# The tail of a graph-attention and expert kernel: softmax in two parts, a root on ScalarE, late chunks as three parts summed by TensorE

## The chip, the cores and the metric

The kernel runs on one core of a Trainium2 chip. Its time is the device time in microseconds of one execution; three runs of it are shown, and one more execution was profiled. In the profile, PE is TensorE's matmul, PEld its weight load, DVE is VectorE, ACT is ScalarE, POOL is GpSimd and SP is SyncE, which issues most of the DMAs. Times inside the profile count from the first instruction of the span.

## The reference, cut to what matters

Four images of 128 channels and 32x32 positions are 4096 tokens of 128 values. A first layer adds a convolution-like mixing inside each image; its normalized result `x` then goes through a graph attention that only serves to choose experts, and through the experts:

```python
h = (x_flat @ W_gat).reshape(M, HEADS, NUM_EXPERTS)          # 4 heads x 4 experts
e = leaky_relu(a_src[src] + a_dst[dst], 0.2)                 # per edge, and one loop per token
ee = exp(e - segment_max(e, dst)[dst])
alpha = ee / (segment_sum(ee, dst)[dst] + 1e-16)
agg = segment_sum(h[src] * alpha[:, :, None], dst) + b_gat
scores = layernorm(agg, ln_gamma, ln_beta).mean(over heads)  # 4 scores per token
topk_s, topk_i = top_k(scores, 2);  w = softmax(topk_s)
out = sum over experts of gate[:, e] * (gelu(x @ W1[e] + b1[e]) @ W2[e] + b2[e])
```

Source indices beyond the 4096 tokens are clipped to the last token, targets beyond it are dropped, so that most of the edges that count come from the last token (the "hot" source). The few others are "cold".

## The kernel before

**Data and stages.** The 4096 tokens are 32 tiles of 128 (tile `t`, position on the partitions) and 8 chunks `j` of 512. The first part of the span makes the first layer chunk by chunk and, on VectorE, picks the cold edges out of the list. Then POOL gathers the features of the cold sources by 128 indirect DMAs, 32 for each of four groups of eight tiles, while TensorE and ScalarE compute all experts of all chunks into `Y` (hidden layer with Gelu, second product) and VectorE counts the hot edges with one-hot products.

**The attention per part.** The tiles are handled in three parts: part 0 is tiles 0 to 15 (chunks 0 to 3), part 1 is tiles 16 to 23 (chunks 4 and 5), part 2 is tiles 24 to 31 (chunks 6 and 7, `LATE`). For a group of gathers, `relayout` on ScalarE orders them by feature, `logits` on VectorE adds the target's term, `weights` on ScalarE takes Exp, `sums` on VectorE reduces over the edges. The last group goes in two halves (`relayout_last`, `logits_last`, `weights_last`, `sums_last` of 1 and then of 0); half 0 takes the last twelve gathers. Then for a part `i`:

- `shares(i)`: the maximum over loop (`t_self`), hot source (`t_hot`) and cold edges; three differences to it. `finish_exp(i)` on ScalarE takes Exp of all three.
- `scores(i)`: hot share times hot count, denominator, its reciprocal, weighted sum of the three features (`agg`), layernorm. The inverse root is a bit trick and three Newton steps on VectorE. `finish_gate(i)` on ScalarE takes Exp of the four scores.
- `ranks(i)`: a score is ranked by comparing it with the three others, ties going to the lower index (masks `below`, `above`).
- `gates(i)`: keeps ranks below 1.5 and divides by the sum; it raises `s_gate`.

**Mixing.** Each token's four expert outputs are scaled by its gates into a buffer `acc` (five buffers, chunk `j` uses `j % 5`), and TensorE adds them up and transposes them at once: products with the identity, accumulated in PSUM. Chunks 0 to 3 are scaled by ScalarE alone (`scale_early`, four activations for each of the four tiles), chunks 4 and 5 half by ScalarE (`scale`) and half by POOL, 16 operations each. Chunks 6 and 7: ScalarE scales expert 0, POOL expert 1, and `mix` on VectorE waits for both and adds experts 2 and 3 in place, eight small operations per chunk, so that TensorE sums two parts. `store(j)` on VectorE adds the residual and hands the chunk to SP, which writes the outputs in the order of chunks.

**Order.** Each engine runs its instructions in the order of the program, by hand. On VectorE the end is: `logits_last(0)`, `shares(2)`, `store(2)`, `sums_last(0)`, `store(3)`, `scores(2)`, `store(4)`, `store(5)`, `ranks(2)`, `gates(2)`, both mixes, `store(6)`, `store(7)`. On ScalarE, behind `weights_last(1)`: `scale_early` from the last tile of chunk 1 through the first of chunk 3, `relayout_last(0)`, two more tiles, `weights_last(0)`, `finish_exp(2)`, the last tile, `scale(4)`, `scale(5)`, `finish_gate(2)`, `scale(6)`, `scale(7)`. TensorE takes the chunks from 0 to 7. `step` counts an operation of VectorE; `chain` also waits for its end.

Of the kernel before, what the change touches and what calls it, by code (L numbers as in the profile page):

```python
# [5 lines left out]
ALU = mybir.AluOpType  # L6
# [99 lines left out]
def build(nc, x, conv_w, conv_b, w_gat, att_src, att_dst, b_gat, ln_gamma, ln_beta, w1, b1, w2, b2, edges, out):  # L106
    ctx = ExitStack()
    with ctx:
# [140 lines left out]
        t_self, t_hot, t_cold, t_den, t_inv, t_max = (th[:, i] for i in range(6))  # L249
# [86 lines left out]
        s_gate = sem("gates_ready")  # L336
        s_mixe = sem("early_scaled_by_act")
# [296 lines left out]
        def _(pe):  # L634
# [182 lines left out]
            for j in range(J):  # L817
                n = EXPERTS if j in EARLY else len(scaled_by(True, j) + scaled_by(False, j))
                if j in EARLY:
                    pe.wait_ge(s_mixe, j + 1)  # L820
                elif j in LATE:
                    pe.wait_ge(s_mixv, LATE.index(j) + 1)
                else:
                    pe.wait_ge(s_mixa, j - len(EARLY) + 1)
                    pe.wait_ge(s_mixp, j - len(EARLY) + 1)
                if j == 2:
                    pe.wait_ge(s_Y, T)
                for q in range(QT):
                    for i in range(n):
                        last = mm(bank[MIX_BANKS[j]][:, q * P:(q + 1) * P], acc[j % ACCS][:, i, q, :], ident[:, :], start=(i == 0), stop=(i == n - 1))  # L830
                last.then_inc(s_tr, 1)

        @block.scalar
        def _(act):
# [208 lines left out]
            with act.If(full):  # L1043
                with act.Fori(0, T * HEADS) as i:
                    act.wait_ge(s_dl, i + 1)
                    A(d_z, d_z, ACT.Exp).then_inc(s_de, 1)
            finish_exp(0)
# [40 lines left out]
            finish_gate(2)  # L1088
# [4 lines left out]
        def _(dve):  # L1093
# [535 lines left out]
            def shares(i):  # L1629

                ts, n = part_of(i)
                v_self, v_hot, v_cold, v_max = (a[:, ts, :] for a in (t_self, t_hot, t_cold, t_max))
                chain(V.tensor_tensor(v_max, v_max, by_target(mb, ts), ALU.max))
                step(V.tensor_tensor(v_self, v_self, v_max, ALU.subtract))
                step(V.tensor_tensor(v_hot, v_hot, v_max, ALU.subtract))
                V.tensor_tensor(v_cold, by_target(mb, ts), v_max, ALU.subtract).then_inc(s_fl, 1)
                dve.wait_ge(s_d, done[0])

            def scores(i):

                ts, n = part_of(i)
                v_self, v_hot, v_cold, v_den, v_inv = (a[:, ts, :] for a in (t_self, t_hot, t_cold, t_den, t_inv))
# [3 lines left out]
                step(V.tensor_tensor(v_hot, v_hot, nhot[:, ts].unsqueeze(2).to_broadcast([P, n, HEADS]), ALU.mult))  # L1646
                chain(V.tensor_tensor(v_den, v_cold, by_target(denb, ts), ALU.mult))
                chain(V.tensor_tensor(v_den, v_den, v_self, ALU.add))
                chain(V.scalar_tensor_tensor(v_den, v_hot, EPS_DEN, v_den, ALU.add, ALU.add))
                step(V.reciprocal(v_inv, v_den))  # L1650
                step(V.tensor_tensor(he(v_agg), he(F[:, ts, 0:HE]), by_head(v_self), ALU.mult))
                chain(V.tensor_tensor(he(v_agg2), he(row(hotf[:, 0:HE], n)), by_head(v_hot), ALU.mult))
                chain(V.tensor_tensor(v_agg, v_agg, v_agg2, ALU.add))
                chain(V.tensor_tensor(he(v_agg2), he(by_target(numb, ts)), by_head(v_cold), ALU.mult))
# [8 lines left out]
                chain(V.tensor_reduce(s1, v_agg2, AX.X, ALU.add))  # L1663
                chain(V.tensor_scalar(s1, s1, 1.0 / HE, EPS_LN, ALU.mult, ALU.add))

                i1, i2 = s1.bitcast(I32), s2.bitcast(I32)
                chain(V.tensor_scalar(i2, i1, 1, None, ALU.logical_shift_right))
                chain(V.tensor_scalar(i2, i2, -1.0, RSQRT_GUESS, ALU.mult, ALU.add))

                step(V.tensor_tensor(v_agg, v_agg, row(lng, n), ALU.mult))  # L1670
                for k in range(NEWTON):
                    chain(V.tensor_tensor(s0, s2, s2, ALU.mult))
                    if k == 0:
                        step(V.tensor_reduce(v_sc, v_agg.rearrange("p t (h e) -> p t e h", e=EXPERTS), AX.X, ALU.add))
                    chain(V.scalar_tensor_tensor(s0, s0, -0.5, s1, ALU.mult, ALU.mult))
                    chain(V.scalar_tensor_tensor(s2, s0, 1.5, s2, ALU.add, ALU.mult))
# [7 lines left out]
            def ranks(i):  # L1684

                ts, n = part_of(i)
                v_agg, v_agg2, v_sc, v_rank = (a[:, ts, :] for a in (agg, agg2, sc, rank))
                s_own = v_sc.unsqueeze(3).to_broadcast([P, n, EXPERTS, EXPERTS])
                s_oth = v_sc.unsqueeze(2).to_broadcast([P, n, EXPERTS, EXPERTS])
                a4, b4 = he(v_agg), he(v_agg2)  # L1690
                step(V.tensor_tensor(a4, s_oth, s_own, ALU.is_ge))
                chain(V.tensor_tensor(b4, s_oth, s_own, ALU.is_gt))
                step(V.tensor_tensor(a4, a4, below[:, :, :].unsqueeze(1).to_broadcast([P, n, EXPERTS, EXPERTS]), ALU.mult))
                chain(V.tensor_tensor(b4, b4, above[:, :, :].unsqueeze(1).to_broadcast([P, n, EXPERTS, EXPERTS]), ALU.mult))
                chain(V.tensor_tensor(a4, a4, b4, ALU.add))
                chain(V.tensor_reduce(v_rank, a4, AX.X, ALU.add))
# [73 lines left out]
            def mix(j):  # L1770

                dve.wait_ge(s_mixa, j - len(EARLY) + 1)
                dve.wait_ge(s_mixp, j - len(EARLY) + 1)
                for q in range(QT):
                    for e in range(EXPERTS // 2):
                        t, e2 = QT * j + q, EXPERTS // 2 + e
                        a = acc[j % ACCS][:, e, q, :]
                        last = V.scalar_tensor_tensor(a, Y[:, t, e2 * C:(e2 + 1) * C], gate[:, t, e2:e2 + 1], a, ALU.mult, ALU.add)  # L1778
                last.then_inc(s_mixv, 1)

            shares(0)
            scores(0)
# [20 lines left out]
            store(2)  # L1803
# [35 lines left out]
```

## Time and profile before

| what | value |
|---|---|
| three runs | 388.86, 390.96, 391.32 us (median 390.96) |
| the profiled execution | 389.52 us, its span 387.8 us |
| busy: PE, DVE, ACT, POOL | 343.9, 318.3, 229.7, 203.2 us |
| mean granted TensorE clock | 0.964 |
| chain that ended last: POOL at L596 (gathers) | 34% of the span |

The page says how long each engine was busy, and follows the work that ended last back from the end of the span. A share of busy time is an average over stages that have different limits; the stage in which a change lies has to be read by itself, from the timelines of the engines there and from the chain of waits.

### The profile page before, as it was taken

Reading aid. Unit: us, or ns where it says so; the run is one execution under the profiler, and the core shown is the slowest. Engines: PE = TensorE matmul, PEld = TensorE weight load, DVE = VectorE, ACT = ScalarE, POOL = GpSimd, SP = SyncE. Lnnn points to the kernel's source line nnn. Section 1 sums busy time; section 2 is a strip of 40 time slices with the busy share of each in tenths; the row PEclk is TensorE's granted clock in tenths of the full one; section 3 lists DMA queues with packets and bytes.
Section 4 is the critical chain, followed back from the end, with each engine's and each line's share of the span. In section 5 each row is a group of like instructions: output and inputs, shape, how many; then the busy total and the mean of one; then the engine's idle time right before and its main releaser. Section 6 shows DMA issues by size and latency. Waiting matters only on the chain.

```text
span 387.8 us, 6669 instructions
## 1 busy us (share of the span) xinstructions
PE 343.9 (89%) x2034; PEld 231.2 (60%) x2034; DVE 318.3 (82%) x1377; ACT 229.7 (59%) x462; POOL 203.2 (52%) x227
## 2 busy tenths in 40 slices
PE   4989899999999999979999979996999769867906
PEld 2735365656565654446688557855957445766906
DVE  0599999999996999979976997997667648797873
ACT  3567668686868676643511457243536589988320
POOL 3213163636333332015777777877777777777020
PEclk9899999999999999999999999999899969989976
DMA  6950000000065000030111111110114111212011
GB/s 210 413 154 3 0 3 0 1 3 0 3 106 66 3 0 0 2 32 10 8 9 9 9 7 9 9 9 7 11 9 9 8 8 8 12 8 82 30 54 54
DMA packets 14522, 13.38 MB, mean 34 GB/s; under 512 B 8715, under 2 KB 12563, under 8 KB 14102
## 3 DMA queue, kind: packets, MB, share of 16 engines
q1 hardware_dynamic: 10390, 11.64, 10.7%
q0 software_dynamic: 4096, 1.32, 6.4%
q8 instruction: 15, 0.25, 0.3%
q14 instruction: 21, 0.17, 0.2%
HBM read 10.42 MB, written 2.52 MB: 33 GB/s over the span
## 4 chain that ended last, share of the span: by engine, by line
DVE 37%; POOL 36%; issue 16%; PE 6%; DMA 4%; ACT 1%; POOLq 0%; SPq 0%; DVEq 0%
POOL G L596 34%; DVE work L1178 6%; DVE work L1174 6%; DVE work L1116 6%; DVE work L1112 5%; DVE half_k L1112 2%; DVE work L1234 2%; POOL work L630 2%; PE bank L830 2%; DMA work<-cold_d 1%; DVE work L1367 1%; PE bank L646 1%; DVE work L1226 1%; PE bank L661 1%; DMA x_sb<-in_x 1%
## 5 line engine op out<-in xcount | busy, mean ns | idle before, releaser
L596 POOL DMA_INDIRECT G<-feat_d,slot_s x128 | 133.5, 1043 | 46.6 <-issue 38.7
L952 ACT ACTIVATE hid<-bank,b_sb 128x512 f32<-128x512 f32 x64 | 42.7, 691 | 61.5 <-PE bank L703 61.4
L703 PE MATMUL bank<-xc,w_sb 128*128 128x512 f32 (+1 forms) x128 | 62.8, 618 | 10.0 <-ACT hid L952 10.0
L715 PEld LDWEIGHTS bank<-w_sb,hid 128*128 128x128 f32 x512 | 62.8, 198 | 13.8 <-issue 9.6
L759 PE MATMUL bank<-work 128*128 128x512 f32 x128 | 66.4, 601 | 3.2 <-POOL work L537 1.6
L715 PE MATMUL bank<-w_sb,hid 128*128 128x128 f32 x512 | 64.7, 283 | 3.0 <-ACT hid L952 3.0
L916 ACT ACTIVATE work<-bank 128x512 f32<-128x512 f32 x64 | 38.3, 600 | 19.1 <-PE bank L751 18.2
L830 PE MATMUL bank<-ident,work 128*128 128x128 f32 x224 | 30.4, 304 | 15.8 <-DVE work L1778 9.7
L703 PEld LDWEIGHTS bank<-xc,w_sb 128*128 128x128 f32 x128 | 21.8, 194 | 32.8 <-ACT hid L952 21.2
L921 ACT ACTIVATE work<-work 128x512 f32<-128x512 f32 x64 | 40.1, 628 | 0.0
L830 PEld LDWEIGHTS bank<-ident,work 128*128 128x128 f32 x224 | 29.7, 219 | 16.3 <-DVE work L1778 9.9
L1335 DVE TENSOR_SCALAR work<-both_b 128x264 bf16<-128x264 bf16 x192 | 33.3, 350 | 6.9 <-PE bank L725 6.1
L1341 DVE TENSOR_SCALAR work<-both_b 128x264 bf16<-128x264 bf16 x192 | 33.2, 348 | 0.8
L759 PEld LDWEIGHTS bank<-work 128*128 128x128 f32 x128 | 22.0, 189 | 18.4 <-issue 11.2
L543 POOL TENSOR_TENSOR hid<-xc,G 128x512 f32<-128x512 f32 x6 | 7.7, 1284 | 45.5 <-ACT G L881 45.5
L1174 DVE MAX8 work<-work 128x8 f32<-128x128 f32 x128 | 29.5, 278 | 0.0
L1178 DVE MATCH_REPLACE8 work<-work 128x128 f32<-128x128 f32 x96 | 25.7, 274 | 0.0
L751 PE MATMUL bank<-work 128*128 128x512 f16 x64 | 24.2, 379 | 0.0
L750 PE MATMUL bank<-work 128*128 128x512 f16 x64 | 24.2, 379 | 0.0
L749 PE MATMUL bank<-work 128*128 128x512 f16 x64 | 24.2, 379 | 0.0
L1112 DVE MAX8 work<-work 128x8 f32<-128x192 f32 (+3 forms) x76 | 23.6, 349 | 0.6
L725 PE MATMUL bank<-work 128*128 128x128 bf16 x396 | 23.6, 220 | 0.4 <-DVE work L1341 0.4
(226 smaller groups left out, 575.5 us busy)
## 6 DMA issues: line engine op xcount, KB each, us to landing
work<-in_L_ffn_edge_index SPq DMA_DIRECT2D x2, 2048.0 KB, 14.4
x_sb<-in_x SPq DMA_DIRECT2D x4, 512.0 KB, 15.2
G<-feat_d,slot_s POOLq DMA_INDIRECT x128, 2.9
out<-x_sb SPq DMA_DIRECT2D x8, 256.0 KB, 2.0
work<-cold_d SPq DMA_DIRECT2D x8, 192.0 KB, 4.8
w_sb<-in_L_ffn_W SPq DMA_DIRECT2D x1, 512.0 KB
w_sb<-in_L_ffn_W SPq DMA_DIRECT2D x2, 256.0 KB
feat_d<-F SPq DMA_DIRECT2D x1, 280.0 KB, 6.9
```

The costliest lines, as they stand in the source:

```text
L596: pool.indirect_dma_start(out=G[:, g * S + i, :], out_offset=None, in_=feat_d[:, :], in_offset=bass.IndirectOffsetOnAxis(ap=slot_s[:, g, i ...
L703: mm(bank[f][:, :], w1_sb[:, e, f * P:(f + 1) * P], xc[:, bass.ds(j * CH, CH)], start=True, stop=True).then_inc(s_hid, 1)
L715: last = mm(bank[2 + q][:, (e - 1) * C:e * C], hid[:, (e - 1) % 2, f, q * P:(q + 1) * P], w2_sb[:, e - 1, f, :], start=False, stop=(e == E ...
L759: mm(bank[B_OUT + k2 % 2][:, :], tT[:, b * MT + m2, :], sim2[:, (i - LAG) % 4, :], start=(m2 == 0), stop=(m2 == MT - 1)).then_inc(s_out, 1)
L830: last = mm(bank[MIX_BANKS[j]][:, q * P:(q + 1) * P], acc[j % ACCS][:, i, q, :], ident[:, :], start=(i == 0), stop=(i == n - 1))
L916: A(relu_b[:, i % 2, :], bank[i % 2][:, :], ACT.Relu, scale=1.0 / UNIT ** 2).then_inc(s_relu, 1)
L921: A(sim2[:, (i - 1) % 4, :], relu_b[:, (i - 1) % 2, :], ACT.Square).then_inc(s_R, 1)
L952: A(hid[:, e % 2, f, :], bank[f][:, :], ACT.Gelu, bias=b1_sb[:, e, f:f + 1]).then_inc(s_gelu, 1)
L1112: at[n] = step(V.max(outs[n][:, TAKE * r:TAKE * (r + 1)], values[n]))
L1174: at[n] = step(V.max(outs[n], chunks[n]))
L1178: at[n] = step(V.match_replace(chunks[n], outs[n], chunks[n], -2 * EMPTY))
L1335: pause(j, V.tensor_scalar(plane(oh_lo, j), values(lo_b, r), float(j), None, ALU.is_equal))
```

## The change

It does six things. (1) The softmax is made in two parts: for all tiles at once, ahead of part 0, Exp of loop and hot source is taken against the maximum of those two alone, and their weighted features and weights are added up; each part then only rescales them by Exp of the difference to the full maximum. (2) For part 2 alone the inverse root is a Sqrt on ScalarE (`last_std`, placed between `scale(5)` and `finish_gate(2)`) and a reciprocal on VectorE. (3) `ranks` compares for equality and for greater into one doubled tile, masks one half and reduces once. (4) `mix` no longer adds to what the others made: it scales experts 2 and 3 of a whole chunk with two operations and adds them into one; TensorE sums three parts. (5) On ScalarE, `relayout_last(0)` stands two tiles after the start of chunk 2 instead of behind the first of chunk 3, and `weights_last(0)` and `finish_exp(2)` ahead of all of chunk 3. (6) `store(2)` to `store(5)` stand behind the mixes.

```diff
+            def own_exp():
+                act.wait_ge(s_ownl, 1)
+                A(th[:, 0:2], th[:, 0:2], ACT.Exp).then_inc(s_owne, 1)
...
-                A(th[:, 0:3, ts, :], th[:, 0:3, ts, :], ACT.Exp).then_inc(s_fe, 1)
+                A(th[:, 2:4, ts, :], th[:, 2:4, ts, :], ACT.Exp).then_inc(s_fe, 1)
...
+            def last_std():
+                ts = slice(*PARTS_OF[2])
+                act.wait_ge(s_lastvar, 1)
+                A(st[0][:, ts], st[1][:, ts], ACT.Sqrt, bias=eps_t[:, :], scale=1.0 / HE).then_inc(s_laststd, 1)
...
             scale_early(2, 1)
+            relayout_last(0)
             scale_early(2, 2)
             scale_early(2, 3)
+            weights_last(0)
+            finish_exp(2)
             scale_early(3, 0)
-            relayout_last(0)
             scale_early(3, 1)
             scale_early(3, 2)
-            weights_last(0)
-            finish_exp(2)
             scale_early(3, 3)
             scale(4)
             scale(5)
+            last_std()
             finish_gate(2)
...
-                chain(V.tensor_tensor(v_max, v_max, by_target(mb, ts), ALU.max))
-                step(V.tensor_tensor(v_self, v_self, v_max, ALU.subtract))
-                step(V.tensor_tensor(v_hot, v_hot, v_max, ALU.subtract))
-                V.tensor_tensor(v_cold, by_target(mb, ts), v_max, ALU.subtract).then_inc(s_fl, 1)
+                chain(V.tensor_tensor(v_den, v_max, by_target(mb, ts), ALU.max))
+                step(V.tensor_tensor(v_max, v_max, v_den, ALU.subtract))
+                V.tensor_tensor(v_cold, by_target(mb, ts), v_den, ALU.subtract).then_inc(s_fl, 1)
...
+                step(V.tensor_tensor(v_den, v_cold, by_target(denb, ts), ALU.mult))
+                step(V.tensor_tensor(v_self, v_self, v_max, ALU.mult))
+                step(V.tensor_tensor(he(v_agg), he(v_agg), by_head(v_max), ALU.mult))
+                step(V.tensor_tensor(he(v_agg2), he(by_target(numb, ts)), by_head(v_cold), ALU.mult))
+                dve.wait_ge(s_d, done[0] - 2)
+                chain(V.scalar_tensor_tensor(v_den, v_self, EPS_DEN, v_den, ALU.add, ALU.add))
                 step(V.reciprocal(v_inv, v_den))
...
+                if i == 2:
+                    V.tensor_reduce(s1, v_agg2, AX.X, ALU.add).then_inc(s_lastvar, 1)
+                    chain(V.tensor_tensor(v_agg, v_agg, row(lng, n), ALU.mult))
+                    step(V.tensor_reduce(v_sc, v_agg.rearrange("p t (h e) -> p t e h", e=EXPERTS), AX.X, ALU.add))
+                    dve.wait_ge(s_laststd, 1)
+                    chain(V.reciprocal(s2, s0))
...
+                step(V.tensor_tensor(a4, s_oth, s_own, ALU.is_equal))
+                step(V.tensor_tensor(b4, s_oth, s_own, ALU.is_gt))
+                dve.wait_ge(s_d, done[0])
+                chain(V.tensor_tensor(a4, a4, below[:, :, :].unsqueeze(1).to_broadcast([P, n, EXPERTS, EXPERTS]), ALU.mult))
+                chain(V.tensor_reduce(v_rank, both, AX.X, ALU.add))
...
             def mix(j):
-                dve.wait_ge(s_mixa, j - len(EARLY) + 1)
-                dve.wait_ge(s_mixp, j - len(EARLY) + 1)
...
+                dve.wait_ge(s_tr, j - ACCS + 1)
+                ts = slice(QT * j, QT * (j + 1))
+                for e in range(EXPERTS // 2, EXPERTS):
+                    step(V.tensor_tensor(acc[j % ACCS][:, e], Y[:, ts, e * C:(e + 1) * C],
+                                         gate[:, ts, e:e + 1].to_broadcast([P, QT, C]), ALU.mult))
+                dve.wait_ge(s_d, done[0])
+                V.tensor_tensor(acc[j % ACCS][:, 2], acc[j % ACCS][:, 2], acc[j % ACCS][:, 3], ALU.add).then_inc(s_mixv, 1)
...
+            step(V.tensor_tensor(t_hot, t_hot, t_max, ALU.subtract))
+            V.tensor_tensor(t_self, t_self, t_max, ALU.subtract).then_inc(s_ownl, 1)
             shares(0)
+            dve.wait_ge(s_owne, 1)
+            step(V.tensor_tensor(he(agg), he(F[:, :, 0:HE]), by_head(t_self), ALU.mult))
+            chain(V.tensor_tensor(t_hot, t_hot, nhot[:, :].unsqueeze(2).to_broadcast([P, T, HEADS]), ALU.mult))
+            step(V.tensor_tensor(t_self, t_self, t_hot, ALU.add))
+            chain(V.tensor_tensor(he(agg2), he(row(hotf[:, 0:HE], T)), by_head(t_hot), ALU.mult))
+            chain(V.tensor_tensor(agg, agg, agg2, ALU.add))
             scores(0)
...
             shares(2)
-            store(2)
             sums_last(0)
...
-            store(3)
             scores(2)
-            store(4)
-            store(5)
             ranks(2)
             gates(2)
+            dve.wait_ge(s_gate, 3)
             for j in LATE:
                 mix(j)
-            for j in LATE:
+            for j in range(2, J):
                 store(j)
```

On TensorE, the sum over `i` of a late chunk runs over three parts instead of two, and a late chunk waits for ScalarE, POOL and `mix`.

## Rows read from the trace of the kernel before

**Rows 1.** Chain of waits, end of the span: start us, us, what.

```profile
349.36 6.75 POOL work L630 x16
356.11 17.74 issue
...
378.03 6.61 PE bank L830 x32
...
384.66 0.69 DVE x_sb L1607
```

**Rows 2.** The tile G from 335 to 360 us: its gathers, and their landing.

```profile
L596 POOL DMA_INDIRECT G<-feat_d,slot_s x12: 940/944/1070, 334.5 to 348.4; - x12
...
DMA to landing us min/median/max: 2.3/2.5/3.3
```

**Rows 3.** VectorE's timeline, tail: start us, us, instruction [idle before <-releaser].

```profile
351.98 0.61 DVE L1460 TENSOR_TENSOR zl<-by_feat,AD 128x320 f32<-128x320 f32 x1 [0.23 <-ACT by_feat L960]
...
355.73 0.67 DVE L1607 TENSOR_TENSOR x_sb<-x_sb,bank 128x512 f32<-128x512 f32 x1
356.32 0.47 DVE L1473 TENSOR_REDUCE denb<-zl 128x16 f32<-128x320 f32 x1
...
361.22 0.69 DVE L1607 TENSOR_TENSOR x_sb<-x_sb,bank 128x512 f32<-128x512 f32 x1 [0.74 <-PE bank L830]
361.82 0.18 DVE L1646 TENSOR_TENSOR th<-th,nhot 128x32 f32<-128x32 f32 x1
...
364.41 0.29 DVE L1656 TENSOR_TENSOR work<-work,th 128x128 f32<-128x128 f32 x1
...
366.04 0.29 DVE L1663 TENSOR_REDUCE st<-work 128x8 f32<-128x128 f32 x1
...
369.26 0.19 DVE L1677 TENSOR_TENSOR sc<-sc,st 128x32 f32<-128x32 f32 x1
...
370.04 1.28 DVE L1607 TENSOR_TENSOR x_sb<-x_sb,bank 128x512 f32<-128x512 f32 x2
371.24 0.28 DVE L1691 TENSOR_TENSOR work<-sc 128x128 f32<-128x128 f32 x1
...
372.93 0.19 DVE L1704 SCALAR_TENSOR_TENSOR gate<-th,gate 128x32 f32<-128x32 f32 x1
...
375.43 4.65 DVE L1778 SCALAR_TENSOR_TENSOR work<-work,gate 128x128 f32<-128x128 f32 x16 [1.62 <-POOL work L630]
```

**Rows 4.** ScalarE's timeline, 329 us to the end.

```profile
329.47 1.28 ACT L999 ACT_TABLE_LOAD   x1
330.77 0.28 ACT L999 ACTIVATE th<-th 128x96 f32<-128x96 f32 x1
...
344.24 7.11 ACT L986 ACTIVATE work<-work,gate 128x128 f32<-128x128 f32 x24
351.25 0.63 ACT L960 ACTIVATE by_feat<-G 128x240 f32<-128x240 f32 x1
...
357.19 4.77 ACT L1015 ACTIVATE work<-work,gate 128x128 f32<-128x128 f32 x16
370.16 0.23 ACT L1004 ACTIVATE gate<-gate 128x32 f32<-128x32 f32 x1 [8.19 <-DVE gate L1682]
```

**Rows 5.** VectorE's timeline, two earlier operations.

```profile
175.28 0.68 DVE L1349 TENSOR_TENSOR prod<-F,adst 128x512 f32<-128x512 f32 x1
...
311.24 0.89 DVE L1444 TENSOR_TENSOR zl<-by_feat,AD 128x320 f32<-128x320 f32 x2 [3.58 <-ACT by_feat L960]
```

**Rows 6.** Stretches: us; PE, PEld, DVE, ACT, POOL busy; PEclk, DMA share, GB/s.

```profile
346.00:350.90 4.90, 4.90 (x32) 4.90 (x31) 3.19 (x7) 4.90 (x18) 4.26 (x8) 0.65 0.23 59
350.90:354.60 3.70, 3.70 (x34) 3.51 (x32) 3.17 (x6) 3.33 (x11) 3.70 (x9) 1.00 0.20 75
...
357.30:368.40 11.10, 10.98 (x96) 10.79 (x96) 9.57 (x34) 4.66 (x16) 0.00 (x0) 1.00 0.13 48
```

**Rows 7.** The same view, while two output chunks are written.

```profile
371.50:373.10 1.60, 0.00 (x0) 0.00 (x0) 1.46 (x7) 0.00 (x0) 0.00 (x0) 1.00 0.88 328
```

More of the change, by code:

```diff
@@ L248, in build @@
         th = sb("th", [P, 6 * T * HEADS])[:, :].rearrange("p (i t h) -> p i t h", i=6, h=HEADS)
-        t_self, t_hot, t_cold, t_den, t_inv, t_max = (th[:, i] for i in range(6))
+        t_self, t_hot, t_max, t_cold, t_den, t_inv = (th[:, i] for i in range(6))
         rank = t_inv
@@ L336, in build @@
         s_gate = sem("gates_ready")
+        s_ownl, s_owne = sem("own_logits_ready"), sem("own_exp_done")
+        s_lastvar, s_laststd = sem("last_variance_ready"), sem("last_deviation_ready")
         s_mixe = sem("early_scaled_by_act")
@@ L825, in _ @@
                     pe.wait_ge(s_mixp, j - len(EARLY) + 1)
+                if j in LATE:
+                    pe.wait_ge(s_mixv, LATE.index(j) + 1)
                 if j == 2:
@@ L1046, in _ @@
                     A(d_z, d_z, ACT.Exp).then_inc(s_de, 1)
+            own_exp()
             finish_exp(0)
@@ L1631, in shares @@
                 ts, n = part_of(i)
-                v_self, v_hot, v_cold, v_max = (a[:, ts, :] for a in (t_self, t_hot, t_cold, t_max))
-                chain(V.tensor_tensor(v_max, v_max, by_target(mb, ts), ALU.max))
-                step(V.tensor_tensor(v_self, v_self, v_max, ALU.subtract))
-                step(V.tensor_tensor(v_hot, v_hot, v_max, ALU.subtract))
-                V.tensor_tensor(v_cold, by_target(mb, ts), v_max, ALU.subtract).then_inc(s_fl, 1)
+                v_cold, v_max, v_den = (a[:, ts, :] for a in (t_cold, t_max, t_den))
+                chain(V.tensor_tensor(v_den, v_max, by_target(mb, ts), ALU.max))
+                step(V.tensor_tensor(v_max, v_max, v_den, ALU.subtract))
+                V.tensor_tensor(v_cold, by_target(mb, ts), v_den, ALU.subtract).then_inc(s_fl, 1)
                 dve.wait_ge(s_d, done[0])
@@ L1641, in scores @@
                 ts, n = part_of(i)
-                v_self, v_hot, v_cold, v_den, v_inv = (a[:, ts, :] for a in (t_self, t_hot, t_cold, t_den, t_inv))
+                v_self, v_max, v_cold, v_den, v_inv = (a[:, ts, :] for a in (t_self, t_max, t_cold, t_den, t_inv))
                 v_agg, v_agg2, v_sc, v_gate = (a[:, ts, :] for a in (agg, agg2, sc, gate))
@@ L1662, in scores @@
                 chain(V.tensor_tensor(v_agg2, v_agg, v_agg, ALU.mult))
[L1663 to L1676, printed above, removed]
+                if i == 2:
[4 more added lines that the diff above has]
+                    chain(V.reciprocal(s2, s0))
+                else:
+                    chain(V.tensor_reduce(s1, v_agg2, AX.X, ALU.add))
+                    chain(V.tensor_scalar(s1, s1, 1.0 / HE, EPS_LN, ALU.mult, ALU.add))
+                    i1, i2 = s1.bitcast(I32), s2.bitcast(I32)
+                    chain(V.tensor_scalar(i2, i1, 1, None, ALU.logical_shift_right))
+                    chain(V.tensor_scalar(i2, i2, -1.0, RSQRT_GUESS, ALU.mult, ALU.add))
+                    step(V.tensor_tensor(v_agg, v_agg, row(lng, n), ALU.mult))
+                    for k in range(NEWTON):
+                        chain(V.tensor_tensor(s0, s2, s2, ALU.mult))
+                        if k == 0:
+                            step(V.tensor_reduce(v_sc, v_agg.rearrange("p t (h e) -> p t e h", e=EXPERTS), AX.X, ALU.add))
+                        chain(V.scalar_tensor_tensor(s0, s0, -0.5, s1, ALU.mult, ALU.mult))
+                        chain(V.scalar_tensor_tensor(s2, s0, 1.5, s2, ALU.add, ALU.mult))
@@ L1686, in ranks @@
                 ts, n = part_of(i)
-                v_agg, v_agg2, v_sc, v_rank = (a[:, ts, :] for a in (agg, agg2, sc, rank))
+                v_sc, v_rank = (a[:, ts, :] for a in (sc, rank))
                 s_own = v_sc.unsqueeze(3).to_broadcast([P, n, EXPERTS, EXPERTS])
                 s_oth = v_sc.unsqueeze(2).to_broadcast([P, n, EXPERTS, EXPERTS])
[L1690 to L1696, printed above, removed]
+                both = prod[:, :, :, :].rearrange("p u e n -> p (u e n)")[:, 0:n * 2 * HE].rearrange("p (t e i) -> p t e i", e=EXPERTS, i=2 * EXPERTS)
+                a4, b4 = both[:, :, :, 0:EXPERTS], both[:, :, :, EXPERTS:]
+                step(V.tensor_tensor(a4, s_oth, s_own, ALU.is_equal))
[3 more added lines that the diff above has]
+                chain(V.tensor_reduce(v_rank, both, AX.X, ALU.add))
             def gates(i):
@@ L1770, in mix @@
             def mix(j):
-                dve.wait_ge(s_mixa, j - len(EARLY) + 1)
-                dve.wait_ge(s_mixp, j - len(EARLY) + 1)
[L1774 to L1779, printed above, removed]
-            shares(0)
+                dve.wait_ge(s_tr, j - ACCS + 1)
[5 more added lines that the diff above has]
+                V.tensor_tensor(acc[j % ACCS][:, 2], acc[j % ACCS][:, 2], acc[j % ACCS][:, 3], ALU.add).then_inc(s_mixv, 1)
+            dve.wait_ge(s_d, done[0])
+            step(V.tensor_tensor(t_hot, t_hot, t_max, ALU.subtract))
+            V.tensor_tensor(t_self, t_self, t_max, ALU.subtract).then_inc(s_ownl, 1)
+            shares(0)
+            dve.wait_ge(s_owne, 1)
[4 more added lines that the diff above has]
+            chain(V.tensor_tensor(agg, agg, agg2, ALU.add))
             scores(0)
```

12 lines of the change are left out of this document (1 added, 11 removed).

## The prediction, made before the change was run

> **What bounds the kernel now.** I read the chain of waits first. Its long middle is POOL issuing gathers; in the tail [rows 1] POOL scales chunks 4 and 5 for 6.75 us, and then comes 17.74 us under "issue". That label hides another engine: POOL stands in front of its next scaling until 373.85, and the only thing that scaling needs is the gate of part 2. The gather tile [rows 2] gives the start of the tail: the last of the issues begins at 348.4 and a gather lands 2.3 to 3.3 us later, so about 350.9. The VectorE timeline [rows 3] shows what fills the tail: logits of the last half at 351.98, store(2) at 355.73, sums from 356.32, store(3) at 361.22 after 0.74 us of waiting for PE, scores from 361.82, two more stores at 370.04, ranks at 371.24, gates at 372.93, and the mixes at 375.43. Then PE needs 6.61 us for chunks 6 and 7, and store(7) at 384.66 is followed by the last write; the span ends at 387.8. ScalarE [rows 4] is not the bound: it waits 8.19 us before the last gate's Exp. So two lines divide the kernel: nothing before 350.9 can shorten it, as no gather is touched, and the 36.9 us behind it are VectorE's chain and then PE's.
>
> **Before the last landing.** VectorE gains two subtractions, and five operations over all 32 token tiles at once (512 elements: 0.68 us a piece [rows 5], less for the narrow ones, together about 2.6 us); scores(0) and ranks(0) lose about 1.3 and 0.5 (the 1.0 and 0.4 worked out below for part 2, at twice the width). Net +0.8 us in part 0, and a new wait for the Exp in front of the wide operations and of scores(0). Cover: VectorE stands idle 3.58 us before the next logits [rows 5]; were that gone, the 0.8 would fall on logits(2), still 20 us ahead of the last landing. ScalarE gains one Exp of about 0.4 us (0.23 for 32 elements, 0.28 for 96 [rows 4]), behind a table load that it needed anyway. In part 1 VectorE saves about 1.4 us, so chunk 1's products finish sooner and store(1) no longer holds up the last logits. What the moved VectorE work does to the gathers is not shown; single gathers range from 940 to 1070 ns [rows 2], so I bound it at 0.5 us to either side and take 0.
>
> **ScalarE's new order.** relayout_last(0) moves ahead of twelve scalings. Before it ran at 351.25 [rows 4], straight behind the 24 scalings from 344.24, 0.296 us each. Now twelve precede it, ScalarE arrives by 347.8 at the latest and waits for the landing at 350.9. Gain for VectorE: 0.35 us. The price: twelve scalings, 3.55 us, now lie behind it. Behind the waiting instruction are queued all of ScalarE's remaining scalings, and PE waits for those. From 351.4: eight scalings to 353.8; the Exp of the last half, whose logits are ready at 351.6 + 2.8 = 354.4, to 354.9; the share Exp to 355.5; then 32 scalings of 0.298 us (16 took 4.77 [rows 4]) to 365.1. Only then comes last_std.
>
> **VectorE's chain.** The terms, each against [rows 3]:
> - relayout earlier: -0.35.
> - store(2) leaves: 356.32 - 355.73 = -0.6; shares has one operation less: -0.15.
> - sums take 4.16, so they ended at 360.48 and scores began at 361.82; without store(3) a branch and a wait remain, 0.3: -1.0.
> - first part of scores: ten operations in 361.82 to 364.41 (2.59) become seven, four of them not waiting for each other: 1.6, bounds 1.4 to 1.8: -1.0.
>
> The variance reduction thus starts at 366.04 - 3.1 = 362.95. The root by Newton steps took from there to 369.26, 3.22 us. VectorE alone would now need about 1.05 (reduction, product and second reduction meanwhile, one reciprocal). But it waits for ScalarE: free at 365.1, a table load of 1.28 to 366.4, the root as long as the Exp of that size (0.23 [rows 4]), 0.1 to wake VectorE: 366.7. So a new wait of about 2.8 us stands in front of the reciprocal, and behind it ranks, gates, mixes and all six stores; ScalarE, POOL, PE and the output queue wait for those in turn. Bounds: 0 if ScalarE were free in time, 2.8 as its order stands; I take 2.8. From 366.7 reciprocal and four short operations reach ranks at 367.75 (they took 0.8 after the root before). Stores 4 and 5 no longer stand there: -1.2. Ranks took 1.69; four operations, the last reduction twice as wide (0.42, between the 0.28 of 128 elements and the 0.68 of 512), make 1.3. The gate's Exp needs its own table again, 366.6 + 1.28 + 0.23 = 368.1, beside ranks. Gates, 0.9 us as before, end at 369.95 instead of 373.8: -3.85.
>
> The load itself: in [rows 4] it took 1.28 us and the Exp began 0.02 after its end, so I take 1.28 for each of the two switches. The Trainium skill (ScalarE: Activation LUTs, What ACT_TABLE_LOAD costs) speaks against mixing exp and sqrt: it puts a switch of sets at about 2.66 us with a drain of about 1.38 behind the load. By that, the root would come 1.38 later and the gate's Exp 2.76, and the sum below would be some 1.8 us worse; the trace shows the load without the drain.
>
> **Mixes.** Before, sixteen small operations, 4.65 us, which began only when POOL was done, 1.62 us after the gate [rows 3]. Now per chunk two products of 512 elements and a sum, 0.6 + 0.68 + 0.68 = 1.95 us, beside ScalarE and POOL. The first eight operations before ran to 378.03, 2.6 us, partly beside POOL, the other eight 2.05; so I add 0.5 for the first chunk and 0.3 for the second. Ready: 372.4 and 374.7. Bounds: no contention, 372.0 and 373.9; the same share of 27% on all six operations, 372.5 and 374.9. The mixes' new waits, for the products of chunks 1 and 2, are long met.
>
> **PE.** Each late chunk has twelve products instead of eight. A product is two matmuls: 96 took 10.98 us where the granted clock was 1.00 (2.4 GHz) [rows 6], 0.114 each; the last 32, after PE had stood idle from 368.3, took 6.61, 0.207 each [rows 1]. At the low level the four more products would cost 8 x 0.207 = 1.65 us a chunk. But PE's idle stretch closes: chunk 2 is ready at 353.9 and takes at most 32 x 0.207 = 6.6 us, to 360.5; chunk 3 is ready at 360.3, chunks 4 and 5 follow at 3.65 us each to 371.4, and chunk 6 starts at 372.4. So I take the full clock: 24 x 0.114 = 2.75 a chunk, 375.2 and 377.95. Even with the root free, PE would run through from 360.4 and end at 376.9; that is set by where ScalarE's scalings lie.
>
> **End.** store(2) to store(5) now come after the mixes: four times 0.6 from 374.7, in PE's shadow; store(6) at 377.1, store(7) at 378.0. Six writes follow each other closely in the output queue; two such moved at 328 GB/s [rows 7], 0.8 us each, so chunk 7's waits about 0.3 for its forerunners. store to end was 387.8 - 385.35 = 2.4. Together 378.7 + 2.4 + 0.3 = 381.4: **6.4 us shorter**.
>
> **Rivals.**
> - *The root is not awaited or ends cheaply* (ScalarE through earlier, no contention): PE's own chain then sets the end, 376.9, and the span ends at 380.0: 7.8 us shorter, 382.6. For it: PE alone is nearly as late. Against: the order in ScalarE's queue is written out.
> - *Each switch costs twice its load* (1.28 more before the root, as much again before the gate's Exp, which then ends 0.4 behind ranks): gates end at 371.6, chunk 6 starts at 374.1, PE ends at 379.6, the span at 383.1: 4.7 us shorter, 385.7. Against: the 0.02 us of [rows 4]. The drain that the Trainium skill's page above states would be such a mechanism; nothing in these rows shows it.
> - *PE's clock stays low for long in the tail.* PE now rests ahead of chunk 2, whose last scalings lie behind the landing. In the old tail, too, it had idled and its clock fell: 0.65 on average in 346.0 to 350.9, and 1.00 in the stretch behind, while PE worked on [rows 6]. From 353.9 PE has 176 matmuls to do; were the first 97 of them at 0.207 (20 us), it would end at 353.9 + 20 + 79 x 0.114 = 382.9 and the span at 386.0: 1.8 us shorter, 388.6, within 1%.
> - *The same to the end: slower.* 176 x 0.207 = 36.4 us: PE ends at 390.3, the span at 393.4, 5.6 longer, 396.0. It turns slower where the low level holds over 24 us of the tail. For it: the last 32 matmuls of the old tail were nearly all at 0.207. Against: PE is fed from 353.9 on with breaks of at most about 1 us, and in [rows 6] it then ran at 1.00.
>
> **The numbers.** The profiled execution took 389.52 (span 387.8, 1.7 around it); it would become 383.1. The runs shown have their median at 390.96 and their mean at 390.4; from the mean 384.0, my prediction. About 1% of 390.96, 3.9 us, is what a measurement of this kernel tells from no change. Chances: forecast 0.69, first rival 0.08, dear switches 0.08, clock low for long 0.10, slower 0.05. Faster 0.85, same 0.10, slower 0.05. The range leaves the last two out: 381.2 (the first rival, 7.8 from the lowest run of 388.9) to 387.4 (dear switches, 1.3 over for mixes, gathers and the spread of the runs, and 0.4 for a chunk 3 at the low level in part).
>
> **What would show it.** ScalarE waits about 3 to 4 us before relayout_last(0); VectorE about 2.8 us before the reciprocal, with a table load ahead of the root on ScalarE; gates end near 370; PE's rows for chunks 6 and 7 at 0.114; no POOL wait in front of the mixes; the six writes end within 3 us of store(7). Wrong if PE shows 0.207 there, if the root comes before 365, or if the last gather lands elsewhere than 350.9 by over 1 us.

## The result, and the profile after

The changed kernel takes 388.28 us (median of 20 runs, 385.60 to 390.21), the kernel before 391.16 (20 runs, 388.86 to 394.38). The ratio is 0.9905 with a 95% interval of 0.9881 to 0.9929: 2.9 us shorter, a gain clear of the noise but just within the 1% that the prediction called no change. 6.4 were forecast, and the stated range ended at 387.4, below this time.

The profiled execution took 388.94 us (span 387.2). Its last gather landed at 353.35, before at 350.81. Rival C below asks how much of that is the change's doing; so that it does not mix with the tail, every time below is counted from the landing, called **L**. The end was at L + 36.97 before and L + 33.85 after; the forecast said L + 30.5 (381.4 - 350.9).

ScalarE's timeline after, from chunk 2 on (start us, us, instruction, idle before it and its releaser), answers to [rows 4]:

```profile
344.88 3.60 ACT L989 ACTIVATE work<-work,gate 128x128 f32<-128x128 f32 x12
353.37 0.62 ACT L963 ACTIVATE by_feat<-G 128x240 f32<-128x240 f32 x1 [4.90 <-DMA G<-feat_d,slot_s]
...
362.73 4.77 ACT L1027 ACTIVATE work<-work,gate 128x128 f32<-128x128 f32 x16
367.52 1.28 ACT L1016 ACT_TABLE_LOAD   x1
368.81 0.30 ACT L1016 ACTIVATE st<-st,eps_t 128x8 f32<-128x8 f32 x1
369.13 1.28 ACT L1011 ACT_TABLE_LOAD   x1
370.43 0.23 ACT L1011 ACTIVATE gate<-gate 128x32 f32<-128x32 f32 x1
372.38 2.45 ACT L1027 ACTIVATE work<-work,gate 128x128 f32<-128x128 f32 x8 [1.73 <-DVE gate L1727]
```

The relayout now waits for the landing, the twelve scalings lie behind it, and the root comes only after `scale(5)`. VectorE's timeline answers to [rows 3]:

```profile
354.09 0.83 DVE L1474 TENSOR_TENSOR zl<-by_feat,AD 128x320 f32<-128x320 f32 x1 [1.71 <-ACT by_feat L963]
...
362.30 0.21 DVE L1659 TENSOR_TENSOR th<-th,denb 128x32 f32<-128x32 f32 x1 [0.25 <-DVE numb L1498]
...
363.77 0.29 DVE L1667 TENSOR_TENSOR work<-work,th 128x128 f32<-128x128 f32 x1
...
365.39 0.29 DVE L1676 TENSOR_REDUCE st<-work 128x8 f32<-128x128 f32 x1
...
369.15 0.20 DVE L1680 RECIPROCAL st<-st 128x8 f32<-128x8 f32 x1 [2.85 <-ACT st L1016]
...
372.16 0.19 DVE L1727 TENSOR_TENSOR gate<-gate,st 128x32 f32<-128x32 f32 x1
372.38 1.29 DVE L1795 TENSOR_TENSOR work<-work,gate 128x512 f32<-128x512 f32 x2
373.71 0.69 DVE L1798 TENSOR_TENSOR work<-work 128x512 f32<-128x512 f32 x1
374.32 1.38 DVE L1795 TENSOR_TENSOR work<-work,gate 128x512 f32<-128x512 f32 x2
375.73 0.74 DVE L1798 TENSOR_TENSOR work<-work 128x512 f32<-128x512 f32 x1
376.40 2.47 DVE L1621 TENSOR_TENSOR x_sb<-x_sb,bank 128x512 f32<-128x512 f32 x4
```

Up to the gates this is the forecast: they end at 372.35, L + 19.00 (19.05 forecast, 23.00 before). The mixes start at once and are over in 4.1 us. But then see POOL and PE in the same stretch:

```profile
372.44 5.66 POOL L633 TENSOR_SCALAR work<-work,gate 128x128 f32<-128x128 f32 x8 [13.43 <-DVE gate L1727]
...
362.88 10.98 PE L833 MATMUL bank<-ident,work 128*128 128x128 f32 x96 [0.70 <-ACT work L989]
376.81 7.22 PE L833 MATMUL bank<-ident,work 128*128 128x128 f32 x48 [2.95 <-POOL work L633]
```

PE waits 2.95 us for POOL, not for a mix. The chain of waits (start us, us, what) says the same: POOL's scalings stand between the gates and PE.

```profile
359.01 13.39 issue
...
372.44 1.39 POOL work L633
373.83 1.33 POOLq L108
375.16 1.56 POOL work L633 x2
...
376.81 7.24 PE bank L833 x48
...
384.08 0.69 DVE x_sb L1621
```

POOL's eight late scalings, by line (ns minimum/median/maximum, first and last start), before:

```profile
L630 POOL TENSOR_SCALAR work<-work,gate x8: 372/372/400, 373.9 to 376.4; 128x128 f32<-128x128 f32 x8
```

and after:

```profile
L633 POOL TENSOR_SCALAR work<-work,gate x8: 369/584/1390, 372.4 to 377.7; 128x128 f32<-128x128 f32 x8
```

The operations are the same, but where they took 2.89 us together they now take 5.66: the first two 1390 and 1350 ns, the next two 800 each, the rest some 370. The long ones are those beside VectorE's mixes; the short ones lie beside its stores, which read one of their two inputs from PSUM.

### The profile page after: what moved, and what is told of

The parts are those of the page before. It is cut to its first block, busy times and chain, and to the rows that moved or that the text cites. A ratio compares the mean times of both kernels' runs of the same rounds, so it can differ in the third digit from the quotient of the medians.

```text
span 387.2 us, 6675 instructions
## 1 busy us (share of the span) xinstructions
PE 350.0 (90%) x2050; PEld 235.2 (61%) x2050; DVE 314.1 (81%) x1345; ACT 232.8 (60%) x466; POOL 207.8 (54%) x227
## 4 chain that ended last, share of the span: by engine, by line
POOL 37%; DVE 36%; issue 15%; PE 6%; DMA 4%; POOLq 1%; ACT 1%; SPq 0%; DVEq 0%
POOL G L599 35%; DVE work L1192 6%; DVE work L1188 6%; DVE work L1130 6%; DVE work L1126 5%; POOL work L633 3%; DVE half_k L1126 2%; DVE work L1248 2%; PE bank L833 2%; DVE work L1381 1%; DMA work<-cold_d 1%; PE bank L649 1%; DVE work L1240 1%; PE bank L657 1%; PE bank L664 1%
## 5 line engine op out<-in xcount | busy, mean ns | idle before, releaser
L599 POOL DMA_INDIRECT G<-feat_d,slot_s x128 | 134.9, 1054 | 46.4 <-issue 38.7
L706 PE MATMUL bank<-xc,w_sb 128*128 128x512 f32 (+1 forms) x128 | 65.1, 638 | 10.1 <-ACT hid L955 10.1
L706 PEld LDWEIGHTS bank<-xc,w_sb 128*128 128x128 f32 x128 | 22.6, 200 | 33.5 <-ACT hid L955 20.7
L833 PE MATMUL bank<-ident,work 128*128 128x128 f32 x240 | 33.2, 308 | 10.4 <-ACT work L989 7.4
L833 PEld LDWEIGHTS bank<-ident,work 128*128 128x128 f32 x240 | 32.4, 222 | 11.1 <-ACT work L989 8.0
```

The source lines that it names most:

```text
L599: pool.indirect_dma_start(out=G[:, g * S + i, :], out_offset=None, in_=feat_d[:, :], in_offset=bass.IndirectOffsetOnAxis(ap=slot_s[:, g, i ...
L706: mm(bank[f][:, :], w1_sb[:, e, f * P:(f + 1) * P], xc[:, bass.ds(j * CH, CH)], start=True, stop=True).then_inc(s_hid, 1)
```

## The experiments

Four explanations stand against each other. **Theory A**: the mixes of 512 elements, with two inputs in SBUF, keep POOL from SBUF; chunk 6 waits for POOL, and that costs 2 us, with the rest in PE's clock. **Rival B**: the root's place behind `scale(5)` is the loss, as the gates are late. **Rival C**: the new work in part 0 slows the gathers, so the landing moves. **Rival D**: what is lost is PE's clock alone. The expectation of each run names its own theories; their letters hold for that run alone (the "Theory B" of the first is D here). Each row of the table is one profiled execution, all numbers in us; "last products" are PE's busy time for chunks 6 and 7, with its matmuls in brackets, two to a product.

| kernel | gates' end − L | POOL's late eight | gates to chunk 6 | last products | end − L |
|---|---|---|---|---|---|
| before | 23.00 | 2.89 | 4.22 | 6.59 (32) | 36.97 |
| before again | 22.96 | 2.90 | 4.24 | 6.38 (32) | 36.73 |
| after | 19.00 | 5.66 | 4.47 | 7.22 (48) | 33.85 |
| after again | 18.94 | 5.66 | 4.46 | 5.60 (48) | 32.86 |
| late chunks without POOL | 18.83 | – | 2.53 | 5.62 (48) | 30.14 |
| ScalarE's old order | 15.87 | 5.66 | 4.46 | 5.60 (48) | 29.79 |
| no mixes | 20.66 | 2.82 | 2.88 | 5.52 (48) | 32.23 |
| Newton for part 2 | 19.93 | 5.67 | 4.46 | 7.22 (48) | 34.77 |
| old mixes | 18.92 | 2.90 | 4.33 | 4.12 (32) | 31.67 |
| mixes in pieces | 18.97 | 4.10 | 3.19 | 5.74 (48) | 31.33 |
| without POOL, old order | 18.29 | – | 3.33 | 5.52 (48) | 30.30 |
| the same, POOL waits | 15.83 | – | 3.09 | 5.52 (48) | 27.60 |

**ScalarE scales experts 0 and 1 of chunks 6 and 7, POOL none.**

```diff
             if j in LATE:
-                return (0,) if act_takes else (1,)
+                return (0, 1) if act_takes else ()
...
-            for j in range(len(EARLY), J):
+            for j in range(len(EARLY), LATE[0]):
                 pool.wait_ge(s_gate, ...)
...
```

PE's wait for POOL in chunks 6 and 7 goes with it.

> The changed kernel, but ScalarE scales experts 0 and 1 of chunks 6 and 7 and GpSimd neither. In the changed kernel the end came 33.85 us after the last gather's landing. Theory A (VectorE's two 512-wide products with two operands in SBUF hold GpSimd's scalings off, so GpSimd makes TensorE late): chunk 6 starts 2.5 us behind the gates instead of 4.5, chunk 7 by 5.2; no idle stretch over 1 us ahead of chunk 6, so its products at 0.114 us; end 30.2 us after the landing, about 384.6 us. Theory B (GpSimd is not what makes the late chunks late; the low clock of TensorE is): under 0.7 us gained, 387.6 to 388.6, products of chunk 6 still near 0.2 us.

Measured: 385.21 us, ratio to before 0.9813 [0.9766, 0.9860]. ScalarE's late scalings and PE:

```profile
369.99 4.79 ACT L1027 ACTIVATE work<-work,gate 128x128 f32<-128x128 f32 x16 [1.72 <-DVE gate L1727]
```

```profile
372.49 5.62 PE L833 MATMUL bank<-ident,work 128*128 128x128 f32 x48 [1.01 <-ACT work L1027]
```

ScalarE does twice its old work at 0.30 us a piece, beside the same mixes, and is not slowed. Chunk 6 starts 2.53 after the gates, where the forecast had 2.45, and the end lies at L + 30.14 (30.5 forecast). With POOL out of the late chunks the end is where the forecast had it. That chunk 6 starts so near to 2.45 is partly luck: PE waits here for ScalarE's eight scalings, about 2.4 us, while the mix that the forecast counted on took only 2.0. A holds.

**The mixes left out** (experts 2 and 3 are missing from chunks 6 and 7), all else as changed.

```diff
-                for e in range(EXPERTS // 2, EXPERTS):
-                    step(V.tensor_tensor(acc[j % ACCS][:, e], Y[...], gate[...], ALU.mult))
...
-                V.tensor_tensor(acc[j % ACCS][:, 2], ..., ALU.add).then_inc(s_mixv, 1)
+                V.sem_inc(s_mixv, 1)
```

> The changed kernel without the three operations of VectorE per late chunk; the third part that TensorE sums is left as it was, so experts 2 and 3 are missing from chunks 6 and 7. Theory A (those operations hold GpSimd off): GpSimd's eight scalings take 2.8 to 3.0 us together instead of 5.66, and TensorE starts chunk 6 about 1.6 us behind the gates. Theory B (GpSimd is slowed by something else, ScalarE's scalings or the writes): over 4 us.

Measured in a single profiled execution: 387.64 us. POOL's eight scalings by line:

```profile
L633 POOL TENSOR_SCALAR work<-work,gate x8: 372/381/388, 374.1 to 376.5; 128x128 f32<-128x128 f32 x8
```

Without VectorE's wide operations each takes its old time: they, and not the later hour or another transfer, hold POOL off. Chunk 6 started 2.88 after the gates, later than the 1.6 expected, because PE was still at chunk 5. The gates themselves came 1.7 late in this execution; the Newton experiment below says why.

**The same work in pieces of 128 elements.**

```diff
-                    step(V.tensor_tensor(acc[j % ACCS][:, e], Y[...], gate[...], ALU.mult))
+                    step(V.tensor_tensor(acc[j % ACCS][:, e, q, :], Y[...], gate[...], ALU.mult))
```

> The changed kernel, but VectorE mixes a late chunk in eight products and four sums of 128 elements instead of two and one of 512; the same elements. Theory A in the form that a wide operation keeps GpSimd out for all of its length: GpSimd's scalings wait for 128-element pieces only, eight take 3 to 4 us instead of 5.66, and VectorE's mixes get slower than the 1.95 us a chunk. If what counts is that VectorE's operations follow each other without a gap, whatever their size: still 5 us or more.

Measured in a single profiled execution: 387.19 us.

```profile
L633 POOL TENSOR_SCALAR work<-work,gate x8: 516/518/591, 373.2 to 376.7; 128x128 f32<-128x128 f32 x8
```

POOL gets in between the short operations and takes 4.10 for eight; nothing takes over 0.6. The price is on VectorE: a chunk's mix takes 3.0 and 2.9 instead of 2.0 and 2.2. So the length of VectorE's single operation matters, and not only that one follows the other.

**The old mixes in the changed kernel** (VectorE adds experts 2 and 3 in place, behind ScalarE and POOL; PE sums two parts).

```diff
-                dve.wait_ge(s_tr, j - ACCS + 1)
...
+                dve.wait_ge(s_mixa, j - len(EARLY) + 1)
+                dve.wait_ge(s_mixp, j - len(EARLY) + 1)
...
-                n = EXPERTS - 1 if j in LATE else EXPERTS
+                n = EXPERTS - 2 if j in LATE else EXPERTS
```

> The changed kernel with the old mixes: VectorE waits for ScalarE and GpSimd and adds experts 2 and 3 in place in sixteen operations, TensorE sums two parts. Theory A (the new mixes only moved the waiting to GpSimd, and TensorE has more to do): GpSimd's eight scalings take 2.9 us, chunk 6 starts 4.2 us behind the gates as now, TensorE needs 6.6 us or less instead of 7.2; the end comes 0 to 1 us sooner, 387.3 to 388.3 us. Rival (the new mixes did shorten the end): over 1 us later, above 389.3 us.

Measured: 386.75 us, ratio 0.9855 [0.9798, 0.9913].

```profile
370.41 2.90 POOL L633 TENSOR_SCALAR work<-work,gate 128x128 f32<-128x128 f32 x8 [14.01 <-DVE gate L1727]
371.96 4.63 DVE L1798 SCALAR_TENSOR_TENSOR work<-work,gate 128x128 f32<-128x128 f32 x16 [1.65 <-POOL work L633]
374.64 4.12 PE L833 MATMUL bank<-ident,work 128*128 128x128 f32 x32 [2.81 <-DVE work L1798]
```

The old way brings chunk 6 to PE 4.33 after the gates, the new one 4.47, and the new one gives PE half as many products again. Part (4) of the change gained nothing that shows: the time without it is not longer, and as its interval overlaps that of the whole change, that it cost something is likely but not shown.

**ScalarE's old order**, with the root where it was put.

```diff
             scale_early(2, 1)
-            relayout_last(0)
             scale_early(2, 2)
             scale_early(2, 3)
-            weights_last(0)
-            finish_exp(2)
             scale_early(3, 0)
+            relayout_last(0)
             scale_early(3, 1)
             scale_early(3, 2)
+            weights_last(0)
+            finish_exp(2)
             scale_early(3, 3)
```

> The changed kernel with ScalarE's old order: relayout_last(0) behind the first tile of chunk 3, two more tiles, then weights_last(0) and finish_exp(2), the last tile, chunks 4 and 5, the root. Theory A (the root waits for twelve scalings that were moved behind the landing): ScalarE no longer idles over 1 us before relayout_last(0), the root's wait on VectorE falls from 2.85 to under 0.4 us, gates end about 16 us after the last landing instead of 19, the end comes 3.0 us sooner, 385.3 us. Rival (the root waits for its table load or for the engine's hand-over, wherever it stands): the wait stays over 2 us and the time within 0.7 us of 388.3.

Measured: 384.35 us, ratio 0.9797 [0.9748, 0.9845]. ScalarE, and then PE:

```profile
352.79 0.66 ACT L963 ACTIVATE by_feat<-G 128x240 f32<-128x240 f32 x1 [1.04 <-DMA G<-feat_d,slot_s]
...
363.26 1.28 ACT L1016 ACT_TABLE_LOAD   x1
364.97 0.30 ACT L1016 ACTIVATE st<-st,eps_t 128x8 f32<-128x8 f32 x1 [0.43 <-DVE st L1676]
```

```profile
373.10 5.60 PE L833 MATMUL bank<-ident,work 128*128 128x128 f32 x48 [2.13 <-POOL work L633]
```

Now ScalarE waits for VectorE's reduction and not the other way round, and the gates end at L + 15.87, 3.13 sooner. Even the old order left ScalarE 1.04 us idle at the relayout in this execution, so moving the relayout ahead gained next to nothing there, and it made the root wait behind twelve more scalings. B is therefore a loss too, but not one that the forecast missed: the 2.8 us stood in its sum. The end came 4.06 sooner than in the first execution of the changed kernel, where the last products took 1.6 more, and 3.07 sooner than in the second, where they took the same 5.60; 3.0 was expected.

**Newton for part 2 as well** (no root on ScalarE).

```diff
-            last_std()
             finish_gate(2)
...
-                if i == 2:
+                if i == 3:
```

> The changed kernel with the three Newton steps on VectorE for part 2, and no root on ScalarE. Theory A (the root is bound by where ScalarE's scalings end, so it gave nothing): 3.2 us of Newton steps replace 1.1 us of work and 2.85 us of waiting, the gates end 0.7 us sooner, 387.3 to 388.3 us. Rival (the root shortened the chain by the 2.2 us of the steps that it replaced): about 390.4 us.

Measured: 387.65 us, ratio 0.9861 [0.9811, 0.9911], not to be told from the changed kernel. From the start of the sums to the end of the gates it took 13.70 against 14.57: with the root waiting for its turn, part (2) cost 0.87. The gates came later all the same, because of this (all engines, from 354 on):

```profile
353.96 3.77 POOL L633 TENSOR_SCALAR work<-work,gate 128x128 f32<-128x128 f32 x9
...
354.23 2.71 DVE L1473 TENSOR_TENSOR zl<-by_feat,AD 128x320 f32<-128x320 f32 x1 [3.43 <-ACT by_feat L963]
...
356.97 0.53 DVE L1475 SCALAR_TENSOR_TENSOR zl<-zl 128x320 f32<-128x320 f32 x1
```

VectorE's first operation on the last logits takes 2.71 us, five times its neighbour of the same size, while POOL's scalings of chunks 4 and 5 run back to back beside it. The same operation took 2.78 in the execution without mixes, 3.25 in the first of the next two experiments, and 0.61 to 0.83 in the eight others in which POOL's scalings lie beside it. In the only one where they do not, the last below, it took 0.49. So POOL seems to hold VectorE off as VectorE's mixes hold POOL off; why VectorE gets in after one scaling in eight executions and only after six or more in three is open.

**Both: late chunks without POOL, and ScalarE's old order**, then **the same with POOL's scalings of chunks 4 and 5 behind the last logits**.

```diff
+            pool.wait_ge(s_l, LAST_G + 2)
             for j in range(len(EARLY), LATE[0]):
                 pool.wait_ge(s_gate, ...)
```

> The changed kernel with both edits: ScalarE scales experts 0 and 1 of chunks 6 and 7, and relayout_last(0) stands in its old place. If the two waits are separate (theory A, gates 3 us sooner by the order, GpSimd out of the way of the late chunks): gates end 15.9 us after the last landing, chunk 6 starts at about 18.5 when TensorE is through with chunk 5, chunk 7 at 21.2, the end 27 us after the landing, about 381.5 us. Rival (they overlap, as TensorE is the bound behind either): no better than the better of the two, 29.8 us after the landing and 384 us.

> Both edits of e5, and GpSimd waits for the last logits (s_l at 5) before it scales chunks 4 and 5. In e5's profile VectorE's first operation of the last logits took 3.25 us instead of 0.5, with GpSimd's scalings running back to back beside it. Theory A (two-operand work of VectorE and GpSimd's scalings keep each other out, in both directions): the first logits operation takes under 0.7 us, gates end 15.3 to 16 us after the last landing instead of 18.3; GpSimd's sixteen scalings, now beside the sums and scores, take 7 to 9 us and end by 12 us after the landing, so that TensorE is not delayed; the end 27 to 28 us after the landing, 380.5 to 382.5 us. Rival (the long operation has another cause, its data or its place): it stays over 2 us in some executions, and the time within 0.7 us of e5's 383.1, or later because chunks 4 and 5 come late.

Measured: 383.13 us, ratio 0.9755 [0.9699, 0.9811], and 382.50 us, ratio 0.9770 [0.9718, 0.9821]. VectorE, POOL and PE of the first:

```profile
354.43 3.25 DVE L1474 TENSOR_TENSOR zl<-by_feat,AD 128x320 f32<-128x320 f32 x1 [1.78 <-ACT by_feat L963]
352.27 6.21 POOL L633 TENSOR_SCALAR work<-work,gate 128x128 f32<-128x128 f32 x16
361.84 18.97 PE L833 MATMUL bank<-ident,work 128*128 128x128 f32 x144 [6.35 <-ACT work L989]
```

and of the second:

```profile
353.12 0.49 DVE L1475 TENSOR_TENSOR zl<-by_feat,AD 128x320 f32<-128x320 f32 x1 [1.74 <-ACT by_feat L964]
355.82 6.90 POOL L634 TENSOR_SCALAR work<-work,gate 128x128 f32<-128x128 f32 x16 [4.85 <-DVE zl L1480]
357.77 19.03 PE L834 MATMUL bank<-ident,work 128*128 128x128 f32 x144 [3.54 <-ACT work L990]
```

The first missed its expected L + 27: its first operation on the last logits was one of the long ones, its gates came at L + 18.29 instead of 15.9, and the end at L + 30.30. In the second the logits go through, PE runs without a break through chunks 3 to 7, and the end lies at L + 27.60. There PE's own 19.03 us bound the tail. That the added wait brought this is not shown: ScalarE's old order without the wait had its gates at L + 15.87, in an execution that was spared the long operation, and the intervals of the two ratios overlap. Both versions are well ahead of before and of the changed kernel.

**Before and after once more, unchanged**, for the landing and the clock.

> The kernel before, unchanged, once more, for the moment of the last gather's landing and the stretch behind it. If the landing differs from execution to execution of the same kernel: 350 to 354 us here (350.8 in the profile before, 353.3 in the one after), and the end 37 us behind it. If the change moved the gathers by 2.5 us: within 0.3 us of 350.8.

> The changed kernel, unchanged, once more. What belongs to the kernel should come again: GpSimd's eight late scalings 5.5 to 5.7 us, chunk 6 starting 4.4 to 4.5 us behind the gates, the root's wait 2.8 us on VectorE. What belongs to the execution may differ: the last landing (350 to 354 us), the length of the first operation of the last logits (0.6 to 3.3 us), and how many of the last 48 matmuls run at the low clock (5.5 to 7.3 us).

Measured in single profiled executions: 388.72 and 388.17 us. PE at the end of the second:

```profile
376.97 5.60 PE L833 MATMUL bank<-ident,work 128*128 128x128 f32 x48 [2.95 <-POOL work L633]
```

POOL's 5.66 and the 2.95 us of waiting come back to the hundredth; the last products take 5.60 instead of 7.22. So the clock's part (D) varies between executions, and POOL's part does not.

On C: the last gather landed at 350.81 and 350.25 in the two profiles of before, and later in all ten with the change in them, 351.12 to 354.10 (mean 352.9). Most of that cannot be the changed instructions, as it is there before the first of them runs (below), and the times do not bear it out. Had the change moved the landing by the whole 2.4 us, the kernel would have gained 1.1, as the tail behind the landing is 3.5 shorter (36.85 and 33.36, means of two profiles each); 2.9 was measured, so an estimate of 0.6 is left for the landing. Gathers 80 to 127, beside which the moved work lies, start within 60.09 and 60.57 us before, and within 60.16 to 61.48 (mean 60.87) in the ten. That is 0.5 us too, at the edge of the bound; with two profiles of before, and two of the ten between them, it is not shown to be the change.

## Why the prediction was wrong

- **Before the last landing.** The landing came at 353.35, beyond the 1 us that was to show the prediction wrong. Of the 2.6 us by which the last gather was issued later than before, 1.26 lie before the first gather and 0.6 in gathers 0 to 80, before any changed instruction; 0.76 lie behind. Over all profiles that last part is the 0.5 above; 0 had been taken. VectorE was idle 5.33 us before logits(2), so the work added in part 0 was covered.
- **ScalarE's new order.** Held, but for a longer wait at the relayout, 4.90 us (3 to 4 forecast); `scale(5)` ended at L + 14.15 (14.2).
- **VectorE's chain.** Held: the first part of scores took 1.47 (1.6), the variance reduction stood at L + 12.04 (12.05), the root's wait was 2.85 (2.8), the gates ended at L + 19.00 (19.05).
- **The table loads.** 1.28 us each, and the root began 0.01 behind the load's end. The drain of about 1.38 us that the Trainium skill (ScalarE: Activation LUTs, What ACT_TABLE_LOAD costs) puts behind a load does not appear in these rows; the measurement decides, and that rival falls.
- **Mixes: the step that failed.** Contention was priced (27%), but charged to VectorE alone, whose operations were hardly slowed (1.29 to 1.38 for two). POOL's scalings got no term: chunk 6 was to start when its mix was ready, which holds only if they keep to their old 2.89. They took 5.66, and chunk 6 started 4.47 after the gates instead of 2.45: **2.0 us**. The old contention was no measure for the new one. The old mixes waited for chunk 6's scalings on POOL ([rows 3], 1.62 us) and so met only POOL's last four, with operations of 128 elements.
- **PE.** The full clock was taken because PE would rest for 1 us only. POOL's lateness made that 2.95, and the 48 matmuls took 7.22 (granted clock 0.76) instead of 5.55: **1.7 us** in this execution. In the second one they took 5.60 (granted clock 1.00), 0.05 more than forecast.
- **End.** From PE's end to the end of the span 3.16 us (3.45 forecast): −0.3; the six writes did not hold each other up. In the second execution it was 3.86, for a reason that is open: the span ends 1.1 after the last write's landing there, instead of 0.4.

Together 2.0 + 1.7 − 0.3 = 3.4, which is 33.85 − 30.5; in the second execution 2.0 + 0.4, which is 32.86 − 30.5. None of the four rivals was this mechanism. *PE's clock stays low for long* came nearest in time (388.6 against 388.28), but by luck: it wanted the first 97 matmuls behind the landing at the low level. Chunk 2's 32 took 5.80 (granted clock 0.64), but the 96 behind them ran at the full one (1.00), and what cost time lay at the end, behind POOL. In the second execution the last matmuls ran at 1.00 as well. (The lower end of the range is 381.1 by its own sum, not 381.2; nothing hangs on it.)

## What to carry to other kernels

When one engine's operations are made fewer and wider, ask what another engine does beside them. Here VectorE's wide mixes were paid for by POOL. Cost both engines over the stretch in which they meet, and try handing the second one's share to a third (ScalarE here, 2.53 instead of 4.47 us). In a queue that runs in order, a wait moved ahead of ready work makes all that work later unless the data has landed by then; the old order, with the scalings first, let the root start as soon as its input was there. Read a tail from the event that starts it, here the last landing, and ask separately whether the change moved that event.

## What was not expected of the hardware

VectorE and POOL slowed each other in both directions. A 128-element scaling of POOL took 1390 ns instead of 372 beside two 512-element products of VectorE. A 320-element operation of VectorE took 0.49 us without POOL's scalings beside it, 0.61 to 0.83 in eight executions with them, and 2.71 to 3.25 in three. The Trainium skill (SBUF — State Buffer, SBUF: two separate sides) describes the port pair that the two share as an exclusive lock held for a whole instruction, between a VectorE operation with two inputs in SBUF and a GpSimd one that reads SBUF, with the other fully blocked. The rows agree on who blocks whom: neither ScalarE's scalings (0.30 us beside the mixes) nor POOL's beside the stores (some 370 ns) were slowed. That the way to SBUF is what they compete for is argued from the stores, with their one input in PSUM, and was not tried by itself. But the wait can last longer than one instruction: POOL's 1390 ns span two of VectorE's products, VectorE's 2.71 us about six of POOL's scalings.

TensorE's last 48 matmuls took 7.22, 7.22 and 5.60, 5.60 us after idle times of 2.95, 2.29 and 2.95, 2.13 us, at granted clocks of 0.76, 0.76 and 1.00, 1.00 (the changed kernel, Newton for part 2; the changed kernel again, ScalarE's old order). The clock granted behind such a break differs between executions of one program, and the idle time alone doesn't tell which it will be.
